# A graph network on one core: the sweeps end with tile 97 of 98, and the messages of a unit are made in two instructions

## What was changed

Tiles 98 and 99 get no slots, and the last supertile has two tiles instead of four on every engine; it is taken out of the loop and written out, with two slices of dense work at each of its places where there was one. The copies that waited on tile counts are kept whole by signalling the two missing tiles at once. In layer 0 the messages of a unit are made by two DVE instructions of two chunks each, with a signal behind each; the PE waits for the pair that it needs, and POOL's ring is released by pairs.

```diff
-MAX_SLOTS = E + MIN_SLOTS * (T - 1)
+MAX_SLOTS = E + MIN_SLOTS * TR
...
             ch.link(dve.tensor_scalar(nslots[:, :], totals_ps[:, 0:T + 1], float(MIN_SLOTS), None, ALU.max))
+            ch.link(dve.memset(nslots[:, TR:T + 1], 0.0))
...
+def tiles_of(s):
+    return TR - s * QUAD if isinstance(s, int) and s == ST - 1 else QUAD
+
+def slices_at(slices, s, place):
+    n = QUAD // tiles_of(s)
+    return slices[n * place:n * place + n]
...
     def supertile(s, first):                     # over_slices
-        for i in range(QUAD):
+        def dense(place):
+            if not first:
+                for piece in slices_at(slices, s, place):
+                    piece(s - 1)
+
+        for i in range(tiles_of(s)):
             t = s * QUAD + i
             lo, early = tile_cuts(core, eng, layer, t)
             visit(lo, t, i, "first")
             if not (first and i == 0):
                 tile_end(t - 1, (i - 1) % QUAD, s if i else s - 1, lo)
-            if not first:
-                slices[SLICES * i](s - 1)
+            dense(SLICES * i)
             with eng.Fori(lo + 1, early) as u:
                 visit(u, t, i, "inner")
-            if not first:
-                slices[SLICES * i + 1](s - 1)
+            dense(SLICES * i + 1)
             visit(early, t, i, "early")
             visit(early + 1, t, i, "late")
-            if not first:
-                slices[SLICES * i + 2](s - 1)
+            dense(SLICES * i + 2)
             visit(early + 2, t, i, "last")
 
     supertile(0, True)
     supertile(1, False)
-    with eng.Fori(2, ST) as s:
+    with eng.Fori(2, ST - 1) as s:
         supertile(s, False)
-    tile_end(T - 1, QUAD - 1, ST - 1, last_unit(core, eng, layer))
+    supertile(ST - 1, False)
+    tile_end(TR - 1, (TR - 1) % QUAD, ST - 1, last_unit(core, eng, layer))
...
-            gather_rounds(core, pool, 0, idx_ready, msg_ready, lambda u, c: u + (1 - RING + AHEAD), gathered, ...)
+            gather_rounds(core, pool, 0, idx_ready, msg_ready, lambda u, c: 2 * u + (c // 2 + 1 - 2 * RING + 2 * AHEAD), gathered, ...)
...
-            dve.sem_inc(msg_ready, AHEAD)
+            dve.sem_inc(msg_ready, 2 * AHEAD)
...
-                m = msg[:, bass.ds(q % 2, 1), :, :].rearrange("p a c m -> p (a c) m")
-                dve.tensor_tensor(m[:, :, 0:HEADS * HD].rearrange("p c (h d) -> p c h d", h=HEADS),
-                                  ring[:, bass.ds((q % RING) * CH, CH), 0:HD].unsqueeze(2).broadcast_to([P, CH, HEADS, HD]),
-                                  m[:, :, HEADS * HD:MSG0].unsqueeze(3).broadcast_to([P, CH, HEADS, HD]), ALU.mult)\
-                    .then_inc(msg_ready, 1)
+                for c in range(0, CH, 2):
+                    m = msg[:, bass.ds(q % 2, 1), c:c + 2, :].rearrange("p a c m -> p (a c) m")
+                    dve.tensor_tensor(m[:, :, 0:HEADS * HD].rearrange("p c (h d) -> p c h d", h=HEADS),
+                                      ring[:, bass.ds((q % RING) * CH + c, 2), 0:HD].unsqueeze(2).broadcast_to([P, 2, HEADS, HD]),
+                                      m[:, :, HEADS * HD:MSG0].unsqueeze(3).broadcast_to([P, 2, HEADS, HD]), ALU.mult)\
+                        .then_inc(msg_ready, 1)
...
-                pe.wait_ge(msg_ready, q + 1 + AHEAD)
                 for c in range(CH):
+                    if c % 2 == 0:
+                        pe.wait_ge(msg_ready, 2 * q + (c // 2 + 1) + 2 * AHEAD)
                     if c % 2 == 0:
                         pe.wait_ge(onehot_ready, CH // 2 * v + (c // 2 + 1))
...
                 nc.scalar.activation(agg[:, i, :], agg_ps[:, i % 2, 0:MSG0], ACT.Copy).then_inc(agg_copied, 1)
+                if isinstance(t, int) and t == TR - 1:
+                    act.sem_inc(agg_copied, T - TR)
```

More of the change, by code:

```diff
@@ L854, in _ @@
         def _(pool):
-            gather_rounds(core, pool, 0, idx_ready, msg_ready, lambda u, c: u + (1 - RING + AHEAD), gathered, core.tab0, ROW0, idx, ring)
+            gather_rounds(core, pool, 0, idx_ready, msg_ready, lambda u, c: 2 * u + (c // 2 + 1 - 2 * RING + 2 * AHEAD), gathered, core.tab0, ROW0, idx, ring)
         @block.vector
         def _(dve):
-            dve.sem_inc(msg_ready, AHEAD)
+            dve.sem_inc(msg_ready, 2 * AHEAD)
             dve.sem_inc(z_ready, AHEAD)
@@ L1680, in supertile, with dense @@
             def supertile(s, first):
-                for i in range(QUAD):
+                def dense(pieces):
+                    if not first:
+                        for piece in pieces:
+                            piece(s - 1)
+                for i in range(tiles_of(s)):
+                    *before, after = [piece for n in range(SLICES) for piece in slices_at(slices, s, SLICES * i + n)]
                     _, early = tile_cuts(core, act, 1, s * QUAD + i)
-                    if not first:
-                        slices[SLICES * i](s - 1)
-                        slices[SLICES * i + 1](s - 1)
+                    dense(before)
                     tile_end(s * QUAD + i, i, s, early + 2)
-                    if not first:
-                        slices[SLICES * i + 2](s - 1)
+                    dense([after])
             supertile(0, True)
             supertile(1, False)
-            with act.Fori(2, ST) as s:
+            with act.Fori(2, ST - 1) as s:
                 supertile(s, False)
+            supertile(ST - 1, False)
+            act.sem_inc(agg_copied, T - TR)
             for piece in slices:
```

## What the kernel has to compute

```python
# layer 0, graph part (x is layer-normalised first)
h_em = x @ emb_w + emb_b                                   # 64 columns
e_ob = sigmoid(s_src[src] + s_dst[dst] + att_b)            # 4 heads
ev = exp(e_ob - max(e_ob))
attn = ev / segment_sum(ev, src)[src]
heads = [segment_sum(attn[:, l:l + 1] * h_em[dst], src) for l in range(4)]
x = x + concatenate(heads)
x = x + experts_ffn(layernorm(x))                          # gate, 4 experts, top 2, shared part
# layer 1, graph part (feats is layernorm(x))
agg = segment_sum(edge_weight[:, None] * feats[dst], src)
degree = segment_sum(edge_weight, src)
x = x + feats + relu(agg / degree[:, None] @ W.T + b)
x = x + routed_ffn(layernorm(x))                           # top half of the nodes
```

## Baseline

| what | before |
|---|---|
| time, median of 3 runs | 7316.96 us (7308.76 to 7326.08) |
| profiled execution: its own time / its span | 7297.16 us / 7295.4 us |
| busy share of the span: PE / DVE / POOL / ACT | 64% / 57% / 66% / 13% |
| layer 0's matmuls of the visits (L1133) | 4024, mean 451 ns; PE idle before them 302.3 us, of it 256.3 us ended by the messages (L903) |
| layer 1's matmuls of the visits (L1548) | 4024, mean 405 ns; PE idle before them 231.9 us, most of it for gathered rows |
| gathers of both layers (L634) | 3248, mean 1016 ns on POOL, idle before them 1284.5 us, of it 957.1 us issue |

### Profiler output for the unedited kernel

One profiled execution on the slowest core, in us unless ns is written; L12 is line 12 of the kernel. 1 busy time (PEld: TensorE's weight loads), 2 busy tenths in 40 slices (PEclk: granted clock), 3 DMA queues, 4 the chain that ended last, 5 costly groups with the idle time before them and its releaser, 6 DMA issues. The chain is left out here.

```text
span 7295.4 us, 119410 instructions
## 1 busy us (share of the span) xinstructions
PE 4684.2 (64%) x19838; PEld 3169.0 (43%) x19839; DVE 4173.0 (57%) x16115; ACT 934.5 (13%) x2664; POOL 4819.7 (66%) x4839
## 2 busy tenths in 40 slices
PE   0133333333333488888888887875899998998981
PEld 0021221221221355555555555543666666666661
DVE  7755555555555466666666666653544444444434
ACT  0000000000000122222222222220111111111110
POOL 0277777777777577776666767644777777777740
PEclk9999999999999798998898989887999999999995
DMA  1000000000000322222222222253333333333344
GB/s 50 5 9 9 9 9 9 9 8 9 9 9 8 92 58 60 55 56 52 55 59 55 58 52 56 55 46 94 110 113 111 110 109 113 110 110 110 110 75 144
DMA packets 346186, 434.09 MB, mean 60 GB/s; under 512 B 173310, under 2 KB 253572, under 8 KB 345224
## 3 DMA queue, kind: packets, MB, share of 16 engines
q0 software_dynamic: 179968, 271.35, 16.9%
q1 hardware_dynamic: 112268, 107.15, 4.7%
q10 hardware_dynamic: 53628, 52.77, 2.2%
HBM read 376.76 MB, written 54.15 MB: 59 GB/s over the span
## 5 line engine op out<-in xcount | busy, mean ns | idle before, releaser
L634 POOL DMA_INDIRECT ring<-tab,idx x3248 | 3300.2, 1016 | 1284.5 <-issue 957.1
L467 POOL DMA_INDIRECT sorted<-rec,slot_at x1568 | 1502.5, 958 | 848.2 <-issue 537.0
L1133 PE MATMUL agg_ps<-msg,onehot 128*128 x4024 | 1219.4, 451 | 302.3 <-DVE msg L903 256.3
L1433 DVE TENSOR_SCALAR onehot<-niota,nrow,weight 128x128 f32<-128x128 f32 x2012 | 688.3, 366 | 1076.0 <-PE agg_ps L1548 962.0
L1548 PE MATMUL agg_ps<-ring,onehot 128*128 x4024 | 1032.7, 405 | 231.9 <-SPq L1409 175.9
L1133 PEld LDWEIGHTS agg_ps<-msg,onehot 128*128 128x128 f32 x4024 | 811.1, 216 | 553.6 <-issue 438.4
L1548 PEld LDWEIGHTS agg_ps<-ring,onehot 128*128 128x128 f32 x4024 | 777.2, 200 | 482.7 <-issue 375.5
L570 PE MATMUL counts_ps<-onehot,not_before 128*128 128x101 bf16 x1568 | 386.1, 267 | 561.6 <-DVE slot_f L497 561.6
L482 DVE TENSOR_SCALAR onehot<-iota_f,rows 128x101 bf16<-128x101 f32 x1568 | 402.9, 284 | 471.3 <-PE counts_ps L570 375.4
L577 PE MATMUL counts_ps<-onehot,before 128*128 128x101 bf16 x1568 | 384.4, 272 | 300.6 <-DVE onehot L482 300.5
L878 DVE TENSOR_TENSOR onehot<-niota,nrow 128x256 f32<-128x256 f32 x1006 | 423.2, 425 | 193.9 <-PE agg_ps L1133 162.4
(11 more groups left out here) (257 smaller groups left out, 4945.2 us busy)
## 6 DMA issues: line engine op xcount, KB each, us to landing
chunk_rows<-chunk_row_numbers SPq DMA_DIRECT2D x103, 512.0 KB
ring<-tab,idx POOLq DMA_INDIRECT x3248
sorted<-rec,slot_at POOLq DMA_INDIRECT x1568, 2.1
xb<-in_x ACTq DMA_DIRECT2D x25, 512.0 KB
tab<-rows ACTq DMA_DIRECT2D x25, 512.0 KB
base<-x ACTq DMA_DIRECT2D x25, 512.0 KB
base<-base SPq DMA_DIRECT2D x25, 512.0 KB, 4.0
out_rows<-base ACTq DMA_DIRECT2D x25, 512.0 KB, 2.8
```

What stands on the lines that cost most here:

```text
L467: nc.gpsimd.indirect_dma_start(core.sorted, bass.IndirectOffsetOnAxis(ap=slot_at[:, s:s + 1], axis=0), rec[:, s, :], None).then_inc(scatte ...
L634: core.nc.gpsimd.indirect_dma_start(ring[:, slot, 0:width], None, table, bass.IndirectOffsetOnAxis(ap=idx[:, slot:slot + 1], axis=0))\
L1133: nc.tensor.matmul(out, onehot[:, c, :], msg[:, bass.ds(q % 2, 1), c, :].rearrange("p a m -> p (a m)"), start=place == "first" and c == 0, ...
L1433: dve.tensor_scalar(onehot[:, c, :], core.niota[:, i % 2, :], core.nrow[:, bass.ds(q * CH + c, 1)], weight[:, bass.ds(q * CH + c, 1)], ALU ...
```

## Forecast, written ahead of the run

In layer 0 PE and DVE take turns waiting; last supertiles are dearer through empty slots gathering one row. From 7317 us, 36 per layer for the tiles and 8 net for split messages give 7237 us, range 7190 to 7280.

## On the chip

Faster: a run takes 1.4% less time than it did.

The kernel takes 7204.31 us (median of 4 runs, 7197.84 to 7235.09) against 7314.91 us before: a ratio of 0.9855, 95% interval [0.9825, 0.9886], that is 83 to 128 us less. The forecast was 7237 us within 7190 to 7280.

The account below looks back on a forecast made before the run.

Parts of the forecast that it names:

- What bounds the last supertile: Last supertiles cost 108 and 99 us against regular 102 and 81, since the empty tiles' slots all gather one row.
- The size of the tiles' part: Removing ten of the last supertile's twenty visits in each layer saves 36 us in layer 0 and 36 in layer 1.
- The dense term: Half of what dense work costs alone behind the sweep, added to half a regular supertile: 25 us layer 0, 26 layer 1.
- The tails: The stretches behind each layer's last visit stay as they are.
- The slow gathers that stay: Tile 97's unfilled slots and the ring's last round keep part of the slow gathers, so no more saving is counted.
- The price of the second message instruction: On DVE, two 512-column instructions cost 0.15 us more for each of some 395 units: 57 us if DVE set every visit.
- The early signal: PE's message waits, 256 us idle, could each end about 0.55 us earlier; net of the split 8 us saved.
- The strongest way to slower: Message pairs cost 0.3 us extra on DVE-bound visits, 118 us, tiles give only 60: 7375 us; slower had chance 0.05.

## Review

### Why the prediction was right, and where its terms were off

The main cause: the two empty tiles. With them taken out and the messages left in one instruction the kernel took 7214.4 us, 98 us under the 7312.2 us of before (ratio 0.9865 [0.9827, 0.9903]); the whole change took 7204.3 us, 110.6 us less (0.9855 [0.9825, 0.9886]). The forecast, 7237 us, had the direction and the cause; its saving of 80 us was too small. Of the gain some 32 us are the slow gathers of the empty tiles' slots; with these gathers out of the way in both kernels the change still saves 65 us (7279.8 to 7214.5), and that is the visits, with what the split adds.

- **What bounds the last supertile.** The forecast said that a sweep's last supertile is dearer than a regular one because the empty tiles' slots all gather one row. This holds: with these slots naming different rows, and all tiles kept, the last supertiles fell from 110.6 to 88.9 us and from 98.5 to 79.9 us and the time by 32 us (ratio 0.9961 [0.9942, 0.998]). What the forecast did not name is how the gathers cost time: in layer 0 a DVE instruction waited 16.8 us for a store, and the PE behind it; in layer 1 the PE waited 18.1 us for gathered rows instead of 5.5, and at a granted clock of 0.88 instead of 1.00 it was busy for 80.5 us instead of 71.4 with nearly the same matmuls.
- **The size of the tiles' part: the term that failed.** It was forecast as 36 us in each layer, with last supertiles of 72 and 63 us: half of a regular supertile, plus half of the dense work's time behind the sweep (25 and 26 us), less 3 or 4 us that hide. Measured were 65.6 and 56.1 us, and sweeps shorter by 41 and 45 us with the tiles alone taken out. The dense term was too large: 65.6 - 51 and 56.1 - 40.5 leave about 15 us in each layer, not the 21 to 23 that were counted. The stretch behind the sweep, read as one supertile's dense work, also holds the last slices of the supertile before it: in layer 0 the down projection runs there twice (from 4915.8 and from 4953.7 us in the trace before), and in layer 1 three of its four parts do. Without these 12 to 13 us the same sum gives about 15 and 17 us, an estimate near what was measured.
- **The tails.** They were to stay as they are. Layer 1's did (53.1 us); layer 0's, from the last visit to the last dense matmul, went from 50.7 to 54.8 us, with the granted clock at 0.75 instead of 0.83, and to 56.4 us at 0.72 with the tiles alone taken out. Why the clock was lower there was not tested.
- **The slow gathers that stay.** The forecast kept a reserve for the empty slots of tile 97 and of the ring's last round. It was not needed: with these slots naming different rows too, the changed kernel took 7214.5 us and its last supertiles the same 65.6 and 56.1 us.
- **The price of the second message instruction.** It was forecast at 0.15 us a unit, 57 us if DVE set every visit. Two instructions of 689 ns against one of 1223 are 0.155 us, and most of it is on the path: with all tiles kept and one signal behind both instructions, the kernel took 7351.5 us, 39 us more (ratio 1.0055 [1.0033, 1.0078]), and layer 0's sweep in the trace 2549.4 instead of 2478.3 us, 71 us more. The Trainium skill, "VectorE: DVE Perf Modes", section on the TRN2 errata, states a fixed extra cost for each instruction and gives (N + 151) / 0.96 ns for an fp32 tensor_tensor add of N elements: 691 ns for 512 and, as an estimate by the same formula, 1224 for 1024. The 689 and 1223 ns of this trace agree.
- **The early signal.** The forecast let it earn the price back and 8 us more. The first is shown, the 8 us are not: layer 0's sweep took 2478.7 us with the split alone against 2478.3 before, and 2428.2 with both parts against 2437.2 with the tiles alone, 0 to 9 us less, which single traces cannot tell from scatter. By time, the split alone has a ratio of 0.998 [0.9961, 1.0], nothing to 28 us. The reason given for so little also shows: PE's idle time for messages fell from 227.7 to 118.2 us between 2450 and 4650 us, and that for the one-hots of chunks 2 and 3, which DVE makes behind the messages, rose from 19.9 to 89.8 us.
- **The strongest way to slower** asked for 0.3 us a unit and only 60 us from the tiles. The price was 39 us by the medians and 71 us by the traces, at most 0.176 us for each of 404 units, the early signal paid it, and the two tiles alone gave 98 us (71 to 126).

What stays open: the two sweeps of the traces account for 86 us (tiles alone) and 91 us (both parts), of which the stretch between the sweeps takes back 6 and 5 us, while the medians show 98 and 111 us. The kernel before has a wide scatter, 7283.7 to 7347.1 us in 25 runs, and its traced execution (7297 us) lies below its median; where its slower executions spend the rest was not traced. The forecast's range, 7190 to 7280 us, holds the measured time, but of the 31 us between its saving of 80 and the measured 111 the sweeps explain 11; the rest was not located.

### What to carry to other kernels

Padding that does no useful work can still cost its whole path: here two empty tiles of a hundred took 1.3% of the time, and in the traces nearly all of it in the last supertile of each sweep. Its slots are best not all pointed at one row: that was a third of the cost here. Before a producer is split so that the consumer can start earlier, look at what the consumer needs next: here the second half of the one-hots came behind the messages, and the gain of the early signal went to the price of the second instruction. To size work that is squeezed into a shorter stretch, take each engine's work in a regular stretch, not a tail that also finishes the stage before.

### What the runs showed of the hardware that was not expected

Gathers whose slots all named one row kept the DMA engines busy while they moved less: in layer 1's last supertile a DMA share of 0.72 at 85 GB/s, against 0.36 at 105 GB/s with the rows spread. In layer 0 a DVE instruction waited 16.83 us for a store of 512 KB that was under way beside such gathers.

The gather instruction on POOL got shorter with the shorter messages, though nothing of it was changed. Groups by line in layer 0 from 2450 to 4650 us (count, busy time and mean ns), in the kernel before:

```profile
L634 POOL DMA_INDIRECT ring<-tab,idx x1468 | 1566.7, 1067 | 634.4 <-issue 431.9 <-DVE msg L903 202.5
```

with the two tiles taken out and the messages in one instruction:

```profile
L635 POOL DMA_INDIRECT ring<-tab,idx x1458 | 1542.4, 1058 | 658.8 <-issue 424.0 <-DVE msg L918 234.9
```

with the whole change:

```profile
L635 POOL DMA_INDIRECT ring<-tab,idx x1464 | 1473.0, 1006 | 726.7 <-issue 401.3 <-DVE msg L919 325.5
```

and with all tiles and the split with one late signal:

```profile
L634 POOL DMA_INDIRECT ring<-tab,idx x1422 | 1425.8, 1003 | 775.0 <-issue 423.1 <-DVE msg L904 352.0
```

The mean is 1067 and 1058 ns beside message instructions of 1223 ns, 1006 and 1003 ns beside those of 689 ns; the median hardly moves (944 ns before, 947 with the whole change), so it is the long ones that got fewer or shorter. POOL does not use what it saves: its idle time until the messages grows from 202.5 to 325.5 us. The Trainium skill, "SBUF — State Buffer", section "SBUF: two separate sides", states that a VectorE instruction with two SBUF inputs and a GpSimd instruction that reads SBUF exclude each other for the length of the instruction. The means agree with a shorter block; no run here shows the lock itself, so the cause is not shown.
